# GpSimd's remainders of the split weight chunks in instructions of 256 columns in place of 512

### Which function is being tuned?

```python
def _fp8_linear_pertensor(x, wq, w_scale, in_scale):
    xq = _div_clamp_fp8(x, in_scale)
    return jnp.einsum('bsi,oi->bso', xq * in_scale, wq) * w_scale
def _gqa(q, k, v):
    scores = jnp.einsum('bsghd,btgd->bghst', q, k) * scale
    p = jax.nn.softmax(scores, axis=-1)
    return jnp.einsum('bghst,btgd->bsghd', p, v)
q = _ln(_fp8_linear_pertensor(ln_out, wq, wq_scale, q_in_scale)...)   # k, v, qx alike; kx, vx from ctx
catq = _div_clamp_fp8(jnp.concatenate([core, xout], axis=-1), proj_smooth)
return jnp.einsum('bsi,oi->bso', catq, wproj) * (proj_in_scale * proj_w_scale)
```

### What does the change do?

Each scaling and each subtraction of GpSimd's pieces is issued as two instructions, on the left and on the right 256 columns. The wait between scaling and subtraction, the one increment at the end and the order of the list stay. 128 x 512 elements are handled as before; 15 instructions become 30.

```diff
                     pool.wait_ge(high_done, SPLIT_NUMBER[c] + 1)
                     low, rows, high, scale = piece_of(c, part)
+                    halves = [slice(0, BANK // 2), slice(BANK // 2, BANK)]
                     if scale is not None:
-                        pool_chain(pool, pool.tensor_scalar(rows, rows, scale, None, ALU.mult))
-                    pool.tensor_tensor(low, rows, high, ALU.subtract).then_inc(low_done["pool"], 1)
+                        for cols in halves:
+                            folded = pool.tensor_scalar(rows[:, cols], rows[:, cols], scale, None, ALU.mult)
+                        pool_chain(pool, folded)
+                    for cols in halves:
+                        done = pool.tensor_tensor(low[:, cols], rows[:, cols], high[:, cols], ALU.subtract)
+                    done.then_inc(low_done["pool"], 1)
```

### What did one profiled run look like?

How to read it: one execution, slowest core, us unless ns; L and a number is a source line. 1 busy time by engine, 2 the same in 40 slices (tenths; PEclk the granted TensorE clock), 3 DMA queues, 4 the chain that set the end, 5 groups by cost and what they waited for, 6 DMA issues and landing times.

```text
span 183.5 us, 3829 instructions; the slowest of 8 cores (181.0 to 183.5 us)
## 1 busy us (share of the span) xinstructions
PE 173.2 (94%) x1088; PEld 145.6 (79%) x1088; DVE 150.4 (82%) x445; ACT 132.5 (72%) x396; POOL 92.5 (50%) x128
## 2 busy tenths in 40 slices
PE   5799999999989999899999999999999999999990
PEld 4456799998556756788886999999988899999970
DVE  0018897999799999999999999999998998784653
ACT  3334955689998999899999999999949733343220
POOL 3222030119658999896988893952332332522131
PEclk9999999999999999999999999999999999999998
DMA  5999993450065998403000840000800000000001
GB/s 121 266 327 307 331 330 132 138 206 4 0 229 175 305 323 298 162 12 110 0 0 0 271 193 0 0 0 4 277 14 4 0 0 4 0 0 5 0 0 57
DMA packets 6355, 21.12 MB, mean 115 GB/s; under 512 B 704, under 2 KB 1088, under 8 KB 6336
## 3 DMA queue, kind: packets, MB, share of 16 engines
q1 hardware_dynamic: 6336, 20.89, 35.1%
HBM read 20.62 MB, written 0.26 MB: 114 GB/s over the span
## 4 chain that ended last, share of the span: by engine, by line
PE 64%; POOL 15%; DVE 6%; issue 6%; DMA 5%; ACT 1%; POOLq 0%; SPq 0%; DVEq 0%
PE p_last L626 9%; PE turn L356 8%; PE cum L592 7%; PE cum L608 6%; POOL head_rstd L1356 6%; PE region L548 5%; PE region L576 5%; POOL raw L1363 4%; PE region L670 3%; PE region L512 3%; DMA raw<-in_qkv 3%; DMA raw<-in_v 3%; PE p_last L576 3%; PE region L697 2%; PE cum L709 2%
## 5 line engine op out<-in xcount | busy, mean ns | idle before, releaser
L1368 POOL TENSOR_TENSOR probs<-probs,precip 128x512 f32<-128x512 f32 x16 | 18.6, 1163 | 17.1 <-DVE precip L1682 17.1
L1356 POOL TENSOR_TENSOR head_rstd<-head_rstd,half_neg 128x4 f32<-128x4 f32 x24 | 25.8, 1077 | 2.0
L1076 ACT ACTIVATE probs<-cum,negmax 128x128 f32<-128x128 f32 x64 | 23.2, 412 | 0.7 <-DVE negmax L1677 0.5
L1058 ACT ACTIVATE qn<-region,head_shift,head_rstd 128x128 f32<-128x128 f32 x52 | 20.1, 517 | 1.9 <-DVE head_shift L1630 1.9
L1390 POOL TENSOR_TENSOR part<-act,weight 128x128 f32<-128x128 f32 x16 | 7.6, 478 | 22.0 <-ACT act L1135 17.1
L548 PEld LDWEIGHTS region<-yt,raw 128*128 128x128 f32 x128 | 15.8, 192 | 1.0 <-issue 0.5
L548 PE MATMUL region<-yt,raw 128*128 128x128 f32 x128 | 16.3, 277 | 0.0
L1076 ACT ACTIVATION_READ_ACCUMULATOR probs<-cum,negmax 128x1 f32 x64 | 16.0, 252 | 0.0
L356 PE MATMUL turn<-ident,qn 128*128 128x128 f32 x96 | 14.2, 274 | 0.2 <-ACT qn L1058 0.2
L356 PEld LDWEIGHTS turn<-ident,qn 128*128 128x128 f32 x96 | 11.4, 141 | 3.4 <-issue 2.0
L1363 POOL TENSOR_SCALAR raw<-raw,fold 128x512 f32<-128x512 f32 x5 | 10.6, 2128 | 5.1 <-ACT split_late_high L328 5.1
(11 more groups left out here) (234 smaller groups left out, 559.9 us busy)
## 6 DMA issues: line engine op xcount, KB each, us to landing
raw<-in_q SPq DMA_DIRECT2D x8, 512.0 KB, 7.2
raw<-in_proj SPq DMA_DIRECT2D x8, 512.0 KB, 12.8
raw<-in_ug SPq DMA_DIRECT2D x4, 512.0 KB, 15.9
raw<-in_w SPq DMA_DIRECT2D x4, 512.0 KB, 6.5
raw<-in_k SPq DMA_DIRECT2D x2, 512.0 KB, 13.5
raw<-in_vx SPq DMA_DIRECT2D x2, 512.0 KB, 9.2
raw<-in_out SPq DMA_DIRECT2D x2, 512.0 KB, 15.1
raw<-in_kx SPq DMA_DIRECT2D x2, 512.0 KB, 9.3
```

The source lines that it names most:

```text
L1058: done = act.activation(qn[:, NORM[item] % QN_RING, h, :], heads[:, h, :], ACT.Identity, bias=head_shift[:, n, h:h + 1], scale=head_rstd[: ...
L1076: done = act.activation(probs[:, n % 2, h, :], p_score[:, h, :], ACT.Exp, bias=negmax[:, n % 2, h:h + 1], accum_out=psums[:, n % 2, h:h + 1])
L1356: pool.tensor_tensor(rstd, rstd, half_neg[:, 0:UNIT], ALU.pow).then_inc(rooted, 1)
L1368: pool.tensor_tensor(probs[:, n % 2], probs[:, n % 2], precip[:, n % 2, :].unsqueeze(2).to_broadcast([P, UNIT, P]), ALU.mult).then_inc(p_n ...
```

### How fast was the old version?

| | before |
|---|---|
| median time | 187.22 us (186.29 to 187.34) |
| the profiled execution: own time, span | 185.24 us, 183.5 us |
| PE busy | 173.2 us (94%) |
| DVE busy | 150.4 us (82%) |
| ACT busy | 132.5 us (72%) |
| POOL busy | 92.5 us (50%), 128 instructions |
| L1363 scaling, POOL | x5, 10.6 us |
| L1364 subtraction into `split_early_low`, POOL | x7, 10.5 us |
| chain that ended last | PE 64%, POOL 15%, DVE 6%, issue 6%, DMA 5% |

### Faster or slower?

Slower: a run takes 1.1% more time than it did.

| | before | after |
|---|---|---|
| median time, 10 runs each | 186.59 us (185.97 to 187.42) | 188.91 us (188.27 to 203.5) |
| ratio after to before | | 1.0113, 95% interval 1.008 to 1.0146 |
| POOL busy, instructions | 92.5 us, 128 | 95.4 us, 143 |
| chain that ended last, share of POOL | 15% | 21% |

The account below looks back on a forecast made before the run. TensorE was taken to bound the kernel from 40 to 118 us. Added starts of at most 0.9 us before 77 us, about half taken back through VectorE, summed to +0.4 us: likeliest 187.6 us, range 186.2 to 189.2 us.

Parts of the forecast that it names:

- GpSimd becomes 2 to 3 us busier: On GpSimd's list: 15 added instructions, at about 0.19 us or 0.15 us each, make GpSimd 2 to 3 us busier.
- The price per division: On GpSimd: a split costs about 0.19 us, or 0.15 us where the next instruction starts before the end.
- the first three pieces cost 0.9 us at most, less a half: Before 77 us: six split instructions on the chain cost 6 x 0.15 = 0.9 us at most, about half taken back.
- TensorE's longest wait with GpSimd behind it: From 40 to 118 us: TensorE's longest wait with a chain through GpSimd behind it is 0.5 us, at 77 us.
- VectorE, with shorter waits for GpSimd, gives half of it back: On the chain before 77 us: VectorE waits 0.3 to 0.6 us less each time, returning about half of 0.9 us.
- the later pieces are mostly hidden: After 77 us: the later split instructions fall where TensorE hardly idles and should mostly be hidden.
- the two engines shut each other out for a whole instruction: GpSimd and VectorE seem to share a memory path held for a whole instruction; a scaling took 2.62 against 1.56 us.
- slower by over 1%: Whole kernel: the outcome of a time more than 1% longer than before, given a chance of 0.20.

### Why was the prediction right in its direction and wrong in its sum?

**The measured outcome and its main cause.** The change added 2.1 us (ratio 1.0113), because dividing 15 GpSimd instructions makes its list about 2.9 us longer (95.4 against 92.5 us busy), and GpSimd's list holds TensorE back twice between 40 and 125 us, though TensorE is 94% busy: on core 4 TensorE lost 1.31 us up to 77 us and 0.82 us behind that, nearly all of it after 109 us. That added instructions are enough for this, with nothing divided, was shown by a kernel with whole pieces and 15 more instructions of 4 columns: it was 3.5 us slower, with GpSimd 3.8 us busier. A part of the 2.1 us may belong to a lowered clock that cores 0 to 3 had in every execution of the kernel after; on cores 4 to 7, which had it not, the slowest core was 1.5 to 1.6 us longer than with whole pieces, and in kernels where part of the pieces was divided, at an unlowered clock, the losses add up to 2.4 us.

**That GpSimd becomes 2 to 3 us busier: right.** It became 2.9 us busier. The price per division was put at 0.15 to 0.19 us, after the time of a GpSimd instruction of 4 columns; it was 0.15 us for a subtraction (1.42 against 1.27 us) and 0.28 us for a scaling (1.84 against 1.56 us). Five of the one and ten of the other give 2.9 us. With the scalings alone divided the kernel lost 1.2 us by 5 more starts, with the subtractions alone 1.2 us by 10.

**That the first three pieces cost 0.9 us at most, less a half: wrong, mis-sized.** On core 4 TensorE lost 1.31 us behind these pieces, and with only these divided the kernel was 1.3 us slower (interval 0.8 to 1.9 us). 0.75 us came behind the very first piece, at 40 us. The prediction was read from core 6, on which that first piece was already unlucky (a scaling of 2.62 us and a TensorE wait of 0.7 us behind it); the seven other cores had no such wait before, and all eight had it after. The prediction also passed over that wait when it put TensorE's longest wait with GpSimd behind it at 0.5 us. From TensorE's waits on core 6 before, 38 to 125 us:

```profile
PE turn L356 <- DVE xn L1564: 0.7, 1, 0.7
```

The tile `xn` is VectorE's, and some 4 us ahead of it VectorE had stood 0.90 us for a root from GpSimd, against 0.63 us on core 4, where TensorE had no such wait.

**That VectorE, with shorter waits for GpSimd, gives half of it back: wrong.** The step of VectorE that had taken 0.96 us did shorten, to 0.67 us, but VectorE then waited 0.91 us for GpSimd's next root in place of 0.90 us. It was held by GpSimd there, and its own gain could pay nothing back. And the gain was core 6's alone: on the seven other cores the same step took 0.28 us before and 0.34 to 0.67 us after, and on core 4 the wait for the root grew from 0.63 to 0.91 us. Of the half that was to be given back, nothing is seen in the rows read.

**That the later pieces are mostly hidden, as TensorE hardly idles there: wrong, and the largest step.** With only the seven later pieces divided the kernel lost 1.1 us, with only the last five of them, those of the output projection, 0.6 us. Before, TensorE had no wait for GpSimd between 77 and 125 us on seven of the eight cores, and after, it kept its pace to 109 us on core 4; but GpSimd's lateness was carried on and came out behind that. The piece at 93 us (chunk q 7 of the projection q) shows where the lateness comes from. GpSimd on core 4, before:

```profile
91.87 1.40 POOL L1368 TENSOR_TENSOR probs<-probs,precip 128x512 f32<-128x512 f32 x1 [0.79 <-DVE precip L1682]
93.26 1.56 POOL L1363 TENSOR_SCALAR raw<-raw,fold 128x512 f32<-128x512 f32 x1
94.90 1.27 POOL L1364 TENSOR_TENSOR split_late_low<-raw,split_late_high 128x512 fp32r<-128x512 f32 x1
...
97.13 0.19 POOL L1355 TENSOR_SCALAR head_rstd<-head_stats 128x4 f32<-128x4 f32 x1
97.41 1.02 POOL L1356 TENSOR_TENSOR head_rstd<-head_rstd,half_neg 128x4 f32<-128x4 f32 x1
```

and after, with VectorE's instruction beside it and ScalarE's step behind it:

```profile
91.39 1.40 POOL L1373 TENSOR_TENSOR probs<-probs,precip 128x512 f32<-128x512 f32 x1 [0.45 <-DVE precip L1687]
92.77 1.83 POOL L1365 TENSOR_SCALAR raw<-raw,fold 128x256 f32<-128x256 f32 x2
94.68 1.41 POOL L1368 TENSOR_TENSOR split_late_low<-raw,split_late_high 128x256 fp32r<-128x256 f32 x2
...
96.91 0.74 DVE L1617 SCALAR_TENSOR_TENSOR split_late_low<-raw,fold,split_late_high 128x512 fp32r<-128x512 f32 x1
97.07 0.63 POOL L1355 TENSOR_SCALAR head_rstd<-head_stats 128x4 f32<-128x4 f32 x1
97.78 1.04 POOL L1356 TENSOR_TENSOR head_rstd<-head_rstd,half_neg 128x4 f32<-128x4 f32 x1
...
99.05 1.15 ACT L1058 ACTIVATE qn<-p_last,head_shift,head_rstd 128x128 f32<-128x128 f32 x3 [0.27 <-DVE head_shift L1635]
```

From the probabilities to the root it is 5.54 us before and 6.39 us after: 0.85 us more for two divisions worth 0.41 us, because the small step of 0.19 us now met VectorE's remainder (96.91 to 97.65 us) and took 0.63 us. ScalarE, which had run through there, idles 0.27 us. It makes the high part of the output projection's chunks next, GpSimd's remainder and the probabilities come behind that, and at 115.27 us TensorE waits 0.41 us for them. This last stretch, from ScalarE at 99 us to TensorE at 115 us, is read from the order of the lists and not shown by a run of its own.

**That the two engines shut each other out for a whole instruction: right.** Two instructions that started within 0.01 us of each other at 108 us, VectorE's subtraction with two SBUF inputs and GpSimd's product, took 0.69 and 1.58 us in the kernel before, and 1.58 and 1.04 us in the kernel with only the first three pieces divided: one ran, the other stood until it was through. The Trainium skill, "SBUF — State Buffer", section "SBUF: two separate sides", describes the port pair of these two engines as "an exclusive lock, not a bandwidth split", held by whichever starts first, where VectorE's instruction runs in a 2-port mode, or has two SBUF inputs while GpSimd's reads SBUF. The trace agrees, with 1.58 us for the one that came second, on either side.

**The forecast as a whole.** The time of 188.91 us lay inside the stated range of 186.2 to 189.2 us, near its upper end, but the likeliest time, 187.6 us, was 1.3 us too low and the rise 2.1 to 2.3 us in place of 0.4 us; "slower by over 1%", which came about by the median ratio, had been given 0.20. That the time fell inside is in good part luck: the range reached 1.4 to 1.6 us to either side of a forecast change of 0.4 us, and two terms of the sum had the mechanism wrong.

**What stays open.** Why a divided scaling costs 0.28 us and a divided subtraction 0.15 us was not tried. In the profile of the change the clock of cores 0 to 3 was lowered from 24 to 42 us. That began 14 us ahead of the first changed instruction of any core (38.39 us), and no profile of the six experiments shows it, so the chip is the likelier cause than the kernel; this is not shown, and neither is what the clock added to the 2.1 us. The parts of the change, measured at an unlowered clock, add up to 2.4 us, whether it is parted into scalings and subtractions (1.2 and 1.2 us) or into the first three pieces and the later seven (1.3 and 1.1 us). In the kernel with only the first three pieces divided, the two instructions that start together at 108 us changed places on five cores of the profile, and TensorE lost 0.61 us behind that on the one read; how much of the 1.3 us is due to this is not separated. In the kernel before they stood so on one core, with nothing divided.

### What carries over to other kernels?

Count instructions on the engine whose list feeds the others, and price a division at a whole start, even where that engine is busy for only half of the span. Hardly any idle time on the engine that bounds the kernel does not mean that its suppliers have slack: look for how long before its use each of their results is ready, not for how long the bounding engine waits. And read more than the slowest core: what it has already lost hides what the other cores still can lose.

### What did the runs show of the hardware?

A GpSimd instruction of 4 columns takes 0.19 us alone, but 0.375 us on average over 15 of them put among VectorE's work, single ones up to 0.74 us. Which of two instructions of VectorE and GpSimd ran first, with starts 0.01 us apart at 108 us, went with a loss of 0.6 us for TensorE by 116 us on the core read.
